# A 16-head attention core on one Trainium2 core: score maxima split before their transpose and sent from ScalarE's queue, two loads moved forward, value matmuls in pairs

## The diff under test

The maxima are split into high and low parts by VectorE while they still lie token by token (128 partitions x 16), both parts are transposed together in bf16, and ScalarE copies the 16 rows out of PSUM and issues one DMA for them on its own queue. The transposes move from steps 1 and 9 to steps 2 and 10, the copies from 2 and 10 to 3 and 11. The two value calls of a group run together at every fourth step, in front of the transposes where both fall on one step. Batches 1 and 2 are loaded before the later chunks are stored, each slot has a semaphore of its own, and the loops over batches 2 to 7 are unrolled. Declarations, waits of `shifted`, and the other engines' loops are cut here:

```diff
-        MHI = sb("MHI", [8, 2 * S], BF16)
-        MLO = sb("MLO", [8, 2 * S], BF16)
+        MHL = sb("MHL", [P, 2 * 2 * 16], BF16)
+        MT = sb("MT", [16, 2 * S], BF16)
...
 # core_pe
-                if n == 0 and isinstance(b, int):
-                    pe.wait_ge((s["qk_in0"], s["qk_in1"])[b], 96)
-                elif n == 0:
-                    pe.wait_ge(s["qk_ready"], b + 1)
+                if n == 0:
+                    pe.wait_ge(s[f"qk_in{b % SLOTS}"], 96 * (b // SLOTS + 1))
...
             def maxima(b, u):
-                pe.wait_ge(s["maxed"], 16 * b + 8 * u + 8)
-                at_least(pe, s["m_lo"], 2 * b + u)
+                pe.wait_ge(s["m_lo"], 2 * b + u + 1)
+                at_least(pe, s["m_out"], 2 * b + u)
                 for qt in range(2):
-                    last = pe.transpose(bank[5][0:8, u * S + qt * P:u * S + (qt + 1) * P],
-                                        MN[:, u * 16 + qt * 8:u * 16 + qt * 8 + 8], IDF[:, :])
+                    o = u * S + qt * P
+                    last = pe.transpose(bank[5][:, :].bitcast(BF16)[0:16, o:o + P],
+                                        MHL[:, u * 32 + qt * 16:u * 32 + qt * 16 + 16], IDB[:, :])
...
-                    q, odd = n // 4, n % 2
-                    if odd and q == 0 and last_:
-                        values(b - 2, 3, n // 2)
-                    if odd and q > 0 and before:
-                        values(b - 1, q - 1, n // 2 % 2)
-                    if n == 1 and before:
+                    q = n // 4
+                    if n % 4 == 2 and q == 0 and last_:
+                        values(b - 2, 3, 0)
+                        values(b - 2, 3, 1)
+                    if n % 4 == 2 and q > 0 and before:
+                        values(b - 1, q - 1, 0)
+                        values(b - 1, q - 1, 1)
+                    if n == 2 and before:
                         maxima(b - 1, 1)
-                    if n == 9 and now:
+                    if n == 10 and now:
                         maxima(b, 0)
...
-            with pe.Fori(2, B) as b:
+            for b in range(2, B):
                 batch(b, True, True, True)
...
 # core_act
-            def high(b, u):
+            def shift(b, u):
+                shifted_in = s["shift1"] if u else s["shift0"]
                 act.wait_ge(s["m_t"], 2 * b + u + 1)
-                at_least(act, s["shift1"] if u else s["shift0"], 32 * b)
-                act.activation(MHI[:, u * S:(u + 1) * S], bank[5][0:8, u * S:(u + 1) * S], ACT.Copy)\
-                    .then_inc(s["m_hi"], 1)
+                at_least(act, shifted_in, 16 * b)
+                act.activation(MT[:, u * S:(u + 1) * S], bank[5][:, :].bitcast(BF16)[0:16, u * S:(u + 1) * S], ACT.Copy)\
+                    .then_inc(s["m_out"], 1)
+                act.wait_ge(s["m_out"], 2 * b + u + 1)
+                o = slot_of(b) + u * 8 * S
+                act.dma_start(QS[SHIFT:SHIFT + 2, o:o + 8 * S].rearrange("o (n t) -> o n t", t=S),
+                              MT[:, u * S:(u + 1) * S]).then_inc(shifted_in, 16)
...
-                    if n == 2 and before:
-                        high(b - 1, 1)
+                    if n == 3 and before:
+                        shift(b - 1, 1)
...
-                    if n == 10 and now:
-                        high(b, 0)
+                    if n == 11 and now:
+                        shift(b, 0)
...
 # core_dve
+            def high(b, u):
+                dve.wait_ge(s["maxed"], 16 * b + 8 * u + 8)
+                at_least(dve, s["m_t"], 2 * b - 1 + u)
+                dve.tensor_copy(half_of(u, 0), maxima_of(u)).then_inc(s["m_hi"], 1)
+
             def low(b, u):
                 dve.wait_ge(s["m_hi"], 2 * b + u + 1)
-                at_least(dve, s["shift1"] if u else s["shift0"], 32 * b)
-                dve.tensor_tensor(MLO[:, u * S:(u + 1) * S], bank[5][0:8, u * S:(u + 1) * S],
-                                  MHI[:, u * S:(u + 1) * S], ALU.subtract).then_inc(s["m_lo"], 1)
+                dve.tensor_tensor(half_of(u, 1), maxima_of(u), half_of(u, 0), ALU.subtract).then_inc(s["m_lo"], 1)
...
-                    if n == 3 and before:
+                    if n == 0 and before:
+                        high(b - 1, 1)
+                    if n == 1 and before:
                         low(b - 1, 1)
...
-                    if n == 11 and now:
+                    if n == 8 and now:
+                        high(b, 0)
+                    if n == 9 and now:
                         low(b, 0)
...
 # core_sp
-            def ready(b):
-                sp.wait_ge((s["qk_in0"], s["qk_in1"])[b % 2], 96 * (b // 2 + 1))
-                sp.sem_inc(s["qk_ready"], 1)
-
-            def shift(b, u):
-                sp.wait_ge(s["m_lo"], 2 * b + u + 1)
-                o = slot_of(b) + u * 8 * S
-                for row, m in ((SHIFT, MHI), (SHIFT + 1, MLO)):
-                    sp.dma_start(QS[row:row + 1, o:o + 8 * S].rearrange("o (n t) -> o n t", t=S),
-                                 m[:, u * S:(u + 1) * S]).then_inc(s["shift1"] if u else s["shift0"], 16)
-
-            for c in range(NC):
+            store_parts(0)
+            load(0)
+            load(1)
+            store_parts(1)
+            load(2)
+            for c in range(2, NC):
                 store_parts(c)
-                if c == 0:
-                    load(0)
-                if c == 2:
-                    load(1)
-            ready(0)
-            for b in range(B + 1):
-                if 1 <= b < B - 1:
-                    load(b + 1)
-                if b >= 1:
-                    shift(b - 1, 1)
-                if b < B:
-                    shift(b, 0)
-                if b + 1 < B:
-                    ready(b + 1)
+            for b in range(SLOTS, B):
+                load(b)
```

More of the change, by code:

```diff
@@ L175, in hybrid_block_kernel @@
         pa = sems("a", norm_names + "q_ps k_ps v_ps q_ev k_ev v_ev b1_ps scored maxed exped pt_ps pt o_ps done")
-        core_names = ("qk_in0 qk_in1 qk_ready scored maxed m_t m_hi m_lo shift0 shift1 st exped pv v_padded raw0 raw1 selected "
+        core_names = ("qk_in0 qk_in1 qk_in2 scored maxed m_hi m_lo m_t m_out shift0 shift1 st exped pv v_padded raw0 raw1 selected "
                       "inverted normed turned o_t projected added")
@@ L447, in shifted @@
                 if n == 0:
-                    pe.wait_ge(s["shift0"], 32 * (b + 1))
+                    pe.wait_ge(s["shift0"], 16 * (b + 1))
                 if n == 8:
-                    pe.wait_ge(s["shift1"], 32 * (b + 1))
+                    pe.wait_ge(s["shift1"], 16 * (b + 1))
                 at_least(pe, s["exped"], 16 * b + n - 1)
@@ L599, in core_act @@
             batch(1, True, True, False)
-            with act.Fori(2, B) as b:
+            for b in range(2, B):
                 batch(b, True, True, True)
@@ L610, in maximum @@
                 if n % 8 == 0:
-                    at_least(dve, s["m_t"], 2 * b - 1 + n // 8)
+                    at_least(dve, s["m_lo"], 2 * b - 1 + n // 8)
                 u = n // 8
@@ L615, in maximum, with half_of, maxima_of @@
                                   op=ALU.max, negate=True).then_inc(s["maxed"], 1)
+            def half_of(u, i):
+                return MHL[:, u * 32:(u + 1) * 32].rearrange("p (t i n) -> p t i n", i=2, n=8)[:, :, i, :]
+            def maxima_of(u):
+                return MN[:, u * 16:(u + 1) * 16].rearrange("p (t n) -> p t n", n=8)
+            def high(b, u):
+                dve.wait_ge(s["maxed"], 16 * b + 8 * u + 8)
+                at_least(dve, s["m_t"], 2 * b - 1 + u)
+                dve.tensor_copy(half_of(u, 0), maxima_of(u)).then_inc(s["m_hi"], 1)
             def low(b, u):
                 dve.wait_ge(s["m_hi"], 2 * b + u + 1)
-                at_least(dve, s["shift1"] if u else s["shift0"], 32 * b)
-                dve.tensor_tensor(MLO[:, u * S:(u + 1) * S], bank[5][0:8, u * S:(u + 1) * S],
-                                  MHI[:, u * S:(u + 1) * S], ALU.subtract).then_inc(s["m_lo"], 1)
+                dve.tensor_tensor(half_of(u, 1), maxima_of(u), half_of(u, 0), ALU.subtract).then_inc(s["m_lo"], 1)
             def picked(lo, n):
@@ L672, in core_dve @@
                 dve.wait_ge(s_pre["u0"], NT + 1)
-            with dve.Fori(2, B) as b:
+            for b in range(2, B):
                 batch(b, True, True, True)
@@ L690, in core_pool @@
                 inner_residual(pool, s_pre)
-            with pool.Fori(1, B) as b:
+            for b in range(1, B):
                 pad(b)
@@ L709, in load @@
                 at_least(sp, s["st"], 16 * (b - SLOTS + 1))
-                sem, o = (s["qk_in0"], s["qk_in1"])[b % 2], slot_of(b)
+                sem, o = s[f"qk_in{b % SLOTS}"], slot_of(b)
                 for i in range(3):
```

## The program it belongs to

```python
scores = jnp.einsum('bhqd,bhkd->bhqk', q, k) / jnp.sqrt(jnp.float32(D))   # 16 heads of 8, 256 tokens
attn = jax.nn.softmax(scores, axis=-1)
o = jnp.einsum('bhqk,bhkd->bhqd', attn, v)
x = x + (o @ wo + bo)
```

## Baseline

| | before |
|---|---|
| time, median of 3 runs | 832.91 us (832.16 to 833.35) |
| the profiled execution's own time | 834.83 us |
| its span in the profile | 833.0 us |
| PE / VectorE / ScalarE busy, share of the span | 77% / 61% / 44% |
| chain of waits: PE, VectorE, DMA, SyncE's queue | 51%, 14%, 11%, 8% |
| chain of waits: transfer of the low parts (QS<-MLO) | 9% |
| reductions of the scores (L614), 384 | 251.8 us, 689 ns each |
| exponentials (L563), 384 | 211.1 us, 560 ns each |
| value matmuls (L483), 1536 | 117.0 us, 378 ns each |
| PE idle before the scores (L440), until the keys had landed | 20.6 us |

### Its profile

The page is one execution under the profiler, slowest core; times in us unless marked ns, Lnnn a source line. Parts: engine busy times, 40 slices in busy tenths (PEclk is TensorE's granted clock), DMA queues, the critical chain, the costliest instruction groups (busy, mean ns, idle before and its releaser), DMA issues.

```text
span 833.0 us, 18386 instructions
## 1 busy us (share of the span) xinstructions
PE 644.6 (77%) x5549; PEld 439.3 (53%) x5549; DVE 512.1 (61%) x1171; ACT 369.7 (44%) x776; POOL 182.9 (22%) x288
## 2 busy tenths in 40 slices
PE   4976598999965768376799989784799989838673
PEld 2654155555543768263566667551355555527673
DVE  7474566776666435686667767364476777563344
ACT  2545065565730324154345545561365657603331
POOL 5106400000003556113000000029000000015662
PEclk8999599999985999697899999976699999957897
DMA  3254923222010111108523330009423320011114
GB/s 80 34 196 113 238 66 74 57 63 53 2 52 22 39 39 43 57 6 241 128 60 81 81 68 1 3 28 233 113 65 81 86 57 1 2 54 42 42 42 121
DMA packets 55483, 59.62 MB, mean 72 GB/s; under 512 B 11049, under 2 KB 47817, under 8 KB 51977
## 3 DMA queue, kind: packets, MB, share of 16 engines
q1 hardware_dynamic: 52488, 52.96, 25.6%
q0 software_dynamic: 2944, 6.04, 2.8%
HBM read 39.83 MB, written 18.74 MB: 70 GB/s over the span
## 4 chain that ended last, share of the span: by engine, by line
PE 51%; DVE 14%; DMA 11%; SPq 8%; issue 6%; ACT 4%; another core or an unknown queue 3%; POOL 1%; DVEq 1%; POOLq 0%; ACTq 0%; PEldq 0%
DMA QS<-MLO 9%; PE bank L483 9%; PE bank L456 8%; PE bank L440 7%; PE bank L878 4%; SPq L702 4%; PE bank L869 4%; SPq L726 2%; PE bank L467 2%; DVE HAT L266 2%; PE bank L300 1%; PE bank L460 1%; PE bank L499 1%; PE bank L512 1%
## 5 line engine op out<-in xcount | busy, mean ns | idle before, releaser
L614 DVE TENSOR_REDUCE MN<-bank 128x2 f32<-128x512 f32 x384 | 251.8, 689 | 139.6 <-PE bank L440 95.0
L563 ACT ACTIVATE PR<-bank 128x512 f32<-128x512 f32 (+1 forms) x384 | 211.1, 560 | 182.6 <-PE bank L456 113.2
L440 PE MATMUL bank<-KS,QS 126*128 (+2 forms) x768 | 159.2, 281 | 26.2 <-DMA KS<-k_parts 20.6
L456 PE MATMUL bank<-QS,KS 128*128 (+2 forms) x768 | 150.3, 269 | 31.1 <-DMA QS<-MLO 30.4
L483 PE MATMUL bank<-PR,VP 128*32 128x256 f32 (+1 forms) x1536 | 117.0, 378 | 0.7 <-ACT PR L563 0.7
L440 PEld LDWEIGHTS bank<-KS,QS 126*128 (+1 forms) x768 | 71.7, 105 | 76.8 <-issue 38.2
L456 PEld LDWEIGHTS bank<-QS,KS 128*128 (+1 forms) x768 | 74.1, 99 | 60.5 <-issue 27.8
L685 POOL COPY VP<-V 128x64 f32 (+1 forms) x96 | 22.3, 238 | 373.5 <-PE bank L483 373.5
L878 PE MATMUL bank<-W,PR 128*128 x368 | 57.3, 305 | 29.1 <-ACT PR L895 28.7
L878 PEld LDWEIGHTS bank<-W,PR 128*128 128x128 f32 x368 | 50.9, 214 | 32.7 <-issue 32.6
L1007 DVE TENSOR_TENSOR PR<-bank,B1C 128x512 f32<-128x512 f32 x46 | 31.8, 691 | 58.6 <-PE bank L869 26.0
(11 more groups left out here) (223 smaller groups left out, 897.4 us busy)
## 6 DMA issues: line engine op xcount, KB each, us to landing
QS<-q_parts SPq DMA_DIRECT2D x72, 192.0 KB
KS<-k_parts SPq DMA_DIRECT2D x72, 192.0 KB
k_parts<-KP SPq DMA_DIRECT2D x12, 384.0 KB, 5.1
q_parts<-QP SPq DMA_DIRECT2D x24, 192.0 KB, 5.5
q_parts<-QP SPq DMA_DIRECT2D x24, 128.0 KB, 5.4
W<-in_w SPq DMA_DIRECT2D x1, 2048.0 KB, 13.4
hat_rows<-HAT SPq DMA_DIRECT2D x8, 256.0 KB, 3.0
XT<-moe_out SPq DMA_DIRECT2D x8, 256.0 KB, 3.5
```

The source lines that it names most:

```text
L440: last = pe.matmul(d, QS[0:SHIFT, bass.ds(slot_of(b) + n * S + qt * P, P)], KS[0:SHIFT, bass.ds(slot_of(b) + n * S, w)], start=True, stop= ...
L456: last = pe.matmul(d, KS[:, bass.ds(slot_of(b) + n * S + kt * P, P)], QS[:, bass.ds(slot_of(b) + n * S + lo, S - lo)], start=True, stop=no ...
L563: act.activation(PR[:, (n % 8) * CH:(n % 8) * CH + w], bank[2 + n % 2][:, 0:w], ACT.Exp, scale=HEAD_SCALE).then_inc(s["exped"], 1)
L614: dve.tensor_reduce(out=o, in_=bank[n % 2][:, :].rearrange("p (t k) -> p t k", k=S), axis=AX_X, op=ALU.max, negate=True).then_inc(s["maxed ...
```

## Forecast, written ahead of the run

TensorE, busy 14.93 of 16 us of a steady batch, was taken to bound the core, beside one wait at step 8. Net 0.9 us a batch, 22 us for 24 batches, plus 1 us at the starts, gave 810 us, range 796 to 830.

## Measured

Slower: a run takes 1.2% more time than it did.

The changed kernel takes 843.5 us (median of 10 runs, 836.89 to 850.3) against 832.72 us for the kernel before, timed beside it (10 runs): a ratio of 1.0116, 95% interval 1.0081 to 1.0152. It is slower, by more than the interval allows for noise. The profiled execution took 841.75 us, its span is 840.0 us.

What follows compares the result with a forecast made beforehand.

Steps and rivals of the forecast that it cites:

- two calls in one go save 0.6 us a batch: Value calls on TensorE: pairing drops one turn in and out, estimated at 0.15 us, 0.6 us for four groups a batch.
- ScalarE's issue was priced at 0.5 us a batch: ScalarE's two DMA issues a batch, about 1.3 us, plus waits for its copies: mostly hidden by slack, 0.5 us charged.
- 0.8 us of the 1.3 us wait for the maxima is saved: TensorE's wait at step 8: maxima leave SyncE's queue, one 634 ns issue goes, transposes come later; 0.8 us saved.
- The start is worth 1 us in all: Start of each core: earlier loads shorten the 20.6 us wait for keys, but stores share the transfers; 1 us in all.
- The way to end slower: At step 8, wait 0.4 us longer; held exponentials 0.5 us, pairing saves 0.6: 0.3 us a batch, 840 us; slower 0.12.

## Review

### Why the prediction was wrong

The prediction was 810 us with a range of 796 to 830; the kernel takes 843.5 us.

**Main cause: the paired value calls.** The step that failed is "two calls in one go save 0.6 us a batch": they cost 18 to 23 us, 0.7 to 1.0 us in each of the 24 batches. With the two calls apart again and all else of the change kept, the kernel takes 820.5 us, 1.0% under the kernel before; put into the kernel before (unrolled, which by itself measures 1.0011 of it), the pairs take it from 831.1 to 847.8 us. The saving on TensorE is real: from the matmul ahead to the next one a pair takes 1.32 us, where a single call takes 0.88 and plain matmuls 0.22, so a group needs 1.10 us and not two times 0.66. But it was counted as if TensorE alone set the pace. Apart, the calls fill every second step, and VectorE (0.69 us a reduction) and ScalarE (0.60 us an exponential) keep up. Paired, three of four steps carry only 0.44 us of TensorE's scores and shifted scores, and TensorE, two PSUM banks ahead at most, waits for its readers; during a pair (1.00 us) the readers run dry, VectorE for 2.01 us at one of them.

**ScalarE's issue was priced at 0.5 us a batch; it depends on the pairs.** The copy, the wait for it and the 0.62 us issue hold ScalarE for about 1.0 us, twice a batch. With the pairs PE waits 30.9 us in all for exponentials, 1.3 us a batch; with the calls apart, and ScalarE still issuing, 1.2 us in all. With SyncE issuing and the pairs kept the kernel takes 827.1 us, 15 to 16 us less, although TensorE then waits 27.3 us for the maxima and not 14.7. In the kernel before, where SyncE issues anyway, the pairs cost 17 to 20 us with a wait of only 3.0 us for the exponentials: there it is the stretch told below, of the loop, that grows. Not shown is whether they cost anything where SyncE issues and that loop is broken; no run has both.

**"0.8 us of the 1.3 us wait for the maxima is saved".** The total fell from 30.4 to 14.7 us, but 9.3 us of that were the waits at the three starts. At step 8, where the prediction looked for it, the wait stood in 15 batches and not in the 24 that the sum multiplies, and fell from 21.1 to 14.7 us, and not because the maxima left SyncE's queue. In all eight kernels that load at step 0 the shifted matmul of step 8, which waits for the maxima, starts 8.6 to 10.8 us after the first load of the coming batch is issued (from the third batch on), whichever queue carries the maxima, and whether they are issued 2.9 or 5.1 us behind that load. The wait shrank, at least in part, because TensorE, held by the exponentials, came later: with the calls apart, where the exponentials hardly hold it, the wait is 19.0 us in all. The Trainium skill says the same of queues (DMA: Bandwidth & Descriptors, "Issuing engines are not separate DMA queues"): transfers from different engines run on the same 16 DMA engines, and only the sequencer's issue time is saved. The trace agrees for the landing. The Trainium skill adds there that the issue is "usually small relative to the DMA itself". The trace does not speak against that (0.62 us, where the waiting matmul follows 3.8 us or more after the issue), but on ScalarE's queue 0.62 us is as long as an exponential.

**A loop, not a sum.** Since step 8 waits for the loads and the loads for the last shifted matmul of a batch, what TensorE does between step 8 and the end of the batch adds to the period in full, and time saved between step 0 and step 8 becomes waiting. With the pairs two whole groups, four calls, stand in the stretch that counts, where there were three single calls; that stretch is usually 8.05 us in the changed kernel and 7.10 with the calls apart, and in the kernel before, unrolled, 7.47 us with pairs and 6.67 without. With the loads issued six steps later the loop is gone and the changed kernel takes 829.5 us. But the pairs then still cost 28.6 us (801.0 without them), with TensorE waiting 30.9 us for exponentials and not 1.2, so the loop is not the whole price of the pairs.

**"The start is worth 1 us in all".** Undersized: from the first scores to the first shifted matmul the three cores save about 12 us. Two waits of TensorE are gone there: 9.3 us for the first maxima, which had stood behind store issues on SyncE's queue, and 4.5 us for the keys of the second batch, which are now loaded ahead of those stores. What each part of the change gave of it was not run by itself. Without the pairs the change is 8 to 10 us faster than the kernel before: the starts, and batches that take 5 us less in all.

**The way to end slower** was seen, at 840 us, by a longer wait for the maxima and held exponentials. The second half happened, at more than twice its price; the first did not; and it still credited the pairing with 0.6 us. That 840 lies near 843.5 is luck.

**Left open.** Why step 8 comes about 9 us after the first load, of which the issues of the six loads take 2.3 us, was not measured by itself. Nor was it tried to pair the calls with more PSUM banks for scores and shifted scores.

### What to carry to other kernels

Where an in-order engine feeds two others through double-buffered banks, spread its other work over the steps: running that work in blocks saves its turn-around and makes the readers idle during a block and late after it. Before counting a saving on the busiest engine, find the wait that ends each period and follow it back; only work between the release and the next trigger counts. And give a small urgent transfer its place in time ahead of a bulk load, not just another queue.

### What the runs showed of the hardware

A transfer of 8 KB issued on ScalarE's queue 2.9 to 4.8 us after six loads began on SyncE's queue was followed by its waiting matmul 4.0 to 7.0 us after its own issue, later the sooner it was issued behind the loads. Issued ahead of them, by 0.34 us in the kernel with the loads moved to step 6, it caused no wait at step 8 in the steady batches; TensorE came there 3.8 us after the issue. In the steady batches an issue takes 0.62 us on ScalarE's queue and 0.62 to 0.64 us on SyncE's.
